# Normalized adjacency with residual and layer norm: x @ weight in its own row block, two held columns in row blocks 10 to 13

**Trace summary.** One profiled execution on the slowest core, in us unless ns is written; L12 is line 12 of the kernel. 1 busy time (PEld: TensorE's weight loads), 2 busy tenths in 40 slices (PEclk: granted clock), 3 DMA queues, 4 the chain that ended last, 5 costly groups with the idle time before them and its releaser, 6 DMA issues. The chain is left out here.

```text
span 946.7 us, 9116 instructions
## 1 busy us (share of the span) xinstructions
PE 808.7 (85%) x3200; PEld 585.5 (62%) x3200; DVE 775.7 (82%) x638; ACT 540.2 (57%) x608; POOL 80.4 (8%) x38
## 2 busy tenths in 40 slices
PE   0044567789988989999999999999999999999996
PEld 0022233334456667777777778878877888888774
DVE  5987767583865868678797989999999899999997
ACT  0000000001059596947878787767768688888885
POOL 0000000000000101001010101010110112222222
PEclk9987879899999999999999999999999999999998
DMA  8999999999999999999999999999999899999951
GB/s 360 421 423 421 422 421 421 421 421 420 420 418 396 420 398 421 417 421 420 412 423 419 420 423 422 421 422 422 420 415 396 324 417 419 418 417 419 419 211 45
DMA packets 61676, 378.28 MB, mean 400 GB/s; under 512 B 6848, under 2 KB 7232, under 8 KB 19008
## 3 DMA queue, kind: packets, MB, share of 16 engines
q1 hardware_dynamic: 53136, 362.63, 92.6%
q10 hardware_dynamic: 8496, 15.08, 4.3%
HBM read 369.82 MB, written 7.86 MB: 399 GB/s over the span
## 5 line engine op out<-in xcount | busy, mean ns | idle before, releaser
L536 DVE TENSOR_TENSOR tile_lo<-tile,tile_hi 128x2048 fp32r<-128x2048 f32 x202 | 457.1, 2287 | 66.8 <-ACT tile_hi L712 66.5
L712 ACT ACTIVATE tile_hi<-tile 128x2048 fp32r<-128x2048 f32 x202 | 380.3, 1910 | 100.7 <-DMA tile<-adj_t 41.5
L885 PE MATMUL acc<-tile_hi,factors 128*128 128x512 f32 x832 | 332.0, 399 | 8.4 <-ACT tile_hi L712 6.8
L886 PE MATMUL acc<-tile_hi,factors 128*128 128x512 f32 x832 | 326.2, 392 | 0.0
L890 PE MATMUL acc<-tile_lo,factors 128*128 128x512 f32 x808 | 220.2, 394 | 5.2 <-DVE tile_lo L536 4.7
L885 PEld LDWEIGHTS acc<-tile_hi,factors 128*128 128x128 f32 x832 | 157.4, 189 | 46.5 <-issue 12.7
L890 PEld LDWEIGHTS acc<-tile_lo,factors 128*128 128x128 f32 x808 | 150.7, 189 | 45.0 <-DVE tile_lo L536 14.4
L886 PEld LDWEIGHTS acc<-tile_hi,factors 128*128 128x128 f32 x832 | 157.4, 189 | 32.9 <-issue 1.2
L472 DVE TENSOR_TENSOR sums<-sums,tile 128x2048 f32<-128x2048 f32 x64 | 146.7, 2292 | 4.9 <-DMA tile<-adj_t 3.4
L873 PE MATMUL acc<-tile,scaled 128*128 128x512 f32 x240 | 113.9, 624 | 30.7 <-DMA tile<-adj_t 30.7
L686 ACT ACTIVATE scaled<-turned 128x508 f32<-128x508 f32 x16 | 9.4, 587 | 162.9 <-PE turned L841 162.9
(11 more groups left out here) (65 smaller groups left out, 342.0 us busy)
## 6 DMA issues: line engine op xcount, KB each, us to landing
tile<-adj_t SPq DMA_DIRECT2D x289, 1024.0 KB, 14.8
tile<-adj SPq DMA_DIRECT2D x20, 1024.0 KB, 12.5
tile_by_factors<-adj_t SPq DMA_DIRECT2D x16, 1024.0 KB, 21.9
tile_by_hi<-adj_t SPq DMA_DIRECT2D x8, 1024.0 KB, 24.2
xt_in<-x_t SPq DMA_DIRECT2D x16, 256.0 KB, 14.2
tile<-adj SPq DMA_DIRECT2D x8, 512.0 KB, 5.7
xt_in<-parked ACTq DMA_DIRECT2D x14, 256.0 KB, 10.2
tile<-adj SPq DMA_DIRECT2D x4, 768.0 KB, 12.4
```

The costliest lines, as they stand in the source:

```text
L536: nc.vector.tensor_tensor(tile_lo[slot_of[t, j]][:, :], tile(t, j), tile_hi[hi_of[n]][:, :].bitcast(f32), ALU.subtract).then_inc(lo_ready, 1)
L712: nc.scalar.activation(tile_hi[hi_of[n]][:, :], tile(t, j), ACT.Copy).then_inc(hi_ready, 1)
L885: nc.tensor.matmul(bank, lo, moving, start=(first and k == 0), stop=False, skip_group_check=again)
L886: mm = nc.tensor.matmul(bank, hi, moving, start=False, stop=False, skip_group_check=again)
```

**Timings so far.**

| | before |
|---|---|
| median of 3 runs | 949.48 us (947.2 to 952.12) |
| the profiled execution | 948.52 us, span 946.7 us |
| TensorE matmul busy | 808.7 us (85%) |
| VectorE busy | 775.7 us (82%) |
| ScalarE busy | 540.2 us (57%) |
| DMA | 378.28 MB, mean 400 GB/s |
| granted TensorE clock, mean | 0.963 |
| loads of 1 MB `tile<-adj_t` | 289 |

**Computes.**

```python
# x: (8192, 128), adj: (8192, 8192), weight: (128, 128), bias: (128,), all float32
deg = jnp.sum(adj, axis=1)
d = deg ** (-0.5)
d = jnp.where(jnp.isinf(d), 0.0, d)
adj_norm = d[:, None] * adj * d[None, :]
support = x @ weight
out = adj_norm @ support + bias
y = x + out
m = jnp.mean(y, axis=-1, keepdims=True)
v = jnp.var(y, axis=-1, keepdims=True)
return (y - m) / jnp.sqrt(v + 1e-5)
```

**Modification.**

`XW_IN` becomes empty, so that x @ weight of row blocks 10 to 15, made in steps 5 to 10 before, is made at the head of its own step, like that of all others. The lent buffers of these row blocks go back to x @ weight at steps 10, 12 and 14 instead of 5, 7 and 9. `REACH` is 2 instead of 1 in row blocks 10 to 13, so the tiles (10,12), (11,13), (12,14) and (13,15) stay in SBUF and aren't loaded a second time. Row block 13 then has no far columns: `FIRST_DONE` is 13 instead of 14, and 13 row blocks are parked instead of 14. The last line changes when VectorE adds the bias for the last row block.

```diff
-    REACH = [4,4,4,3,3,3,3,2,2,2,1,1,1,1,1,0]
+    REACH = [4,4,4,3,3,3,3,2,2,2,2,2,2,2,1,0]
 
     BY_ROWS = range(6,12)
 
-    XW_IN = {r: r - 5 for r in range(10, NT)}
+    XW_IN = {}
...
-                if n == last_steps_from[-1] - BIAS_BEFORE:
+                if n == max(last_steps_from[-1] - BIAS_BEFORE, last_steps_from[-2] + RESIDUAL):
                     add_bias(NT - 1)
```

**Effect.** Change in run time: -0.24%.

| | before | changed |
|---|---|---|
| median | 948.81 us (20 runs) | 946.79 us (20 runs) |
| ratio | | 0.9976, 95% interval 0.9966 to 0.9986 |
| the profiled execution | 948.52 us, span 946.7 us | 949.78 us, span 948.0 us |
| DMA | 378.28 MB | 373.57 MB |
| VectorE busy | 775.7 us | 779.7 us |

The change gains 0.24% by the ratio, 2.3 us, and 2.0 us between the medians; 5.5 us were forecast. The profiled execution of the changed kernel was the slowest of its 20 runs. So its trace is used for the length of single steps, never for the whole time.

What follows compares the result with a forecast made beforehand. The prediction took the DMA engines as the limit up to about 300 us, then both they and TensorE near their limits. About 4 us from the earlier part and 1.5 us from gaps gave 949.5 - 5.5 = 944 us, range 934 to 956.

Steps and rivals of the forecast that it cites:

- The sign: Whole kernel: predicted to become faster, with chances faster 0.47, same 0.31, slower 0.22.
- Saved loads give nothing directly where TensorE is the limit: Second half: four tile loads fewer, 10.0 us of DMA, bring no direct gain, since TensorE keeps all its products.
- 4 us from the earlier part: Steps 5 to 10: moving six x @ weight out takes 1.6 MB, 3.7 us, from the DMA-bound part; about 4 us gained.
- x @ weight at the head of later steps: Steps 10 to 15: x @ weight at their head was named as counting against the gain, without a size.
- 1.5 us from the gaps: Between 330 and 745 us: of together 14 us that TensorE still loses, about 1.5 us would be won.
- four products out of the last step: Last step: four products, 2.72 us of TensorE each, move from it into steps 13 to 16; none is removed.
- The strongest way to the slower side: Steps 12 to 15: held tiles leave too few buffers; a second dip, 5 us or more, makes 955 us; slower 0.22.

**Why the forecast gain was more than twice the measured one.**

The sign was right: 0.24% faster (946.79 against 948.81 us). The size was not. 5.5 us were forecast, of them 4 us from moving x @ weight out of a stretch limited by the DMA engines and 1.5 us from TensorE's gaps. Measured were 2.0 us between the medians, 2.3 us by the ratio. In what follows a step is the stretch between d of one row block and the next, and the last d is that of row block 15.

**Main cause.** The gain comes from the second held column in row blocks 10 to 13, and from the order of the work that it brings, not from the loads that it saves. The held column alone gives 0.30% (945.67 us, ratio 0.9970, 0.9958 to 0.9981). The kernel before, with the same four second loads cut to 1 KB and nothing else changed, gives nothing (ratio 0.9998, 0.9986 to 1.0011), though that takes 4.2 MB, 10 us, from the DMA engines. Holding the column moves three products, 2.72 us of TensorE each, from behind the last d into the three steps ahead of it. The two traces, of the held column alone and of the short loads, show what this costs and brings. Ahead of the last d the three steps take 117.5 instead of 110.8 us, 6.7 us more. Behind it the fourteenth of the 16 output row blocks gets its last scaling after 191.6 instead of 193.3 us, and the rest, in which TensorE now has no product left instead of three, takes 9.4 instead of 17.9 us. That is 3.6 us less from d of row block 12 on, and 2.8 us by the ratio of the runs. The 17.9 to 18.0 us without the held column and 9.4 us with it stand in all eight traces. That the saved loads are worth nothing is shown for the old order only. That the order brings the gain follows from this and from the sum; one parked row less belongs to the same part and was not tested apart.

**"Saved loads give nothing directly where TensorE is the limit."** Right, and shown by those four short loads: TensorE was busy 149.3 of 150 us between 750 and 900 us with 418 GB/s and with 396 GB/s. In the changed kernel the saved bytes became a deeper hole between 690 and 750 us (310 instead of 370 GB/s). The Trainium skill, in "Perfetto Trace Analysis", section "Optimization Strategies", puts the goal as keeping the matmul engine going and working on the engines that block it when it is idle; the trace agrees: here it wasn't idle (at most 0.7 us in 150 us), so less DMA bought no time.

**"4 us from the earlier part."** This is the step that failed. The prediction took the DMA engines as the limit up to 300 us. It named x @ weight at the head of later steps as a cost, but gave it no price, and that is the term that was missing. The credit is near the truth for one kernel: with x @ weight moved alone d of row block 10 came 3.0 us earlier (527.96 instead of 530.98 us). The cost isn't nothing. In the kernel before, TensorE has no idle time between 531 and 672 us (all of 44.8, 47.4 and 48.9 us in three steps), and with the 0.9 us of x @ weight in each of these steps they were 0.6, 1.0 and 0.9 us longer. At d of row block 13 only 0.4 us were left, and the move alone is worth 0.15% (947.14 us, 0.9975 to 0.9996), 1.4 us. Cutting the moved x loads to 2 KB changed nothing in this (d of row block 13 at 671.36 instead of 671.57 us): it is engine work that was moved to a dearer place, not the bytes. That more than 0.4 us remain at the end has to do with the trace of the kernel before, which takes 1.5 us longer from the last d to the end (212.7 us) than those of four other kernels that make the same products there (211.2 to 211.3 us). Against the trace of the four short loads, x @ weight moved alone is 3.7 us early at d of row block 10, 1.1 us at that of row block 13, and 1.1 us at the end.

**The two parts together.** On top of the held column the move brings nothing that can be measured (0.9976 with both, 0.9970 with the held column alone, and the intervals overlap). Its cost grows there. From d of row block 10 to that of 15 the kernel before takes 203.0 us and x @ weight moved alone 205.6 us, 2.6 us more; the held column alone takes 210.2 us and both together 215.7 us, 5.5 us more. Making x @ weight of row blocks 14 and 15 ahead again gave back 3.5 us of that in the trace, yet nothing in the median (946.67 us). The credit can't be seen in the changed kernel's trace either, where d of row block 10 comes at 531.26 us. With x @ weight moved alone it came at 527.96 us, and up to step 10 the two programs are the same. At d of row block 8 they already stand 3.2 us apart (437.63 and 434.40 us), which is chance between runs, so whether the changed kernel has the early gain in most of its runs stays open.

**"1.5 us from the gaps."** Too small as a number for the held column, which gave 2.8 us, and with the wrong reason. The gain isn't a gap closed by less DMA traffic, but a shorter end against a later last d. The prediction also moved four products out of the last step, into the steps 13 to 16; step 16 is the last step, so only three left it.

**The strongest way to the slower side**, too few buffers in steps 12 to 15 and a second dip of 5 us or more, did not occur at that size. With the held column alone the step that ends with d of row block 13 kept TensorE busy for all of its 50.55 us, and the next two were longer by 2.2 and 2.8 us, about one product of 2.72 us each. With both parts TensorE idled 3.3 us instead of 1.6 us in the step to the last d. That went when x @ weight of row blocks 14 and 15 was made ahead again (1.1 us), so part of such a dip is there, and it comes with the late x @ weight. Whether through its work or through the buffer that it lends for longer isn't told apart.

**What to carry to other kernels.**

When several resources are near their limits at once or in turn, price a moved piece of work at the place where it lands, on every engine that it uses, not only at the place that it leaves. Bytes saved where another engine is full only made a hole in the transfers here (310 instead of 370 GB/s); cutting just those loads short is a cheap test of what they are worth. Products moved across the point that releases the last work pay before it and earn behind it (6.7 us against 10.3 us here), so measure both sides. And before a difference of 3 us between two traces is given a cause, compare them where their programs are still the same: here two such stretches were 3.2 us apart.

**What the runs showed of the hardware.**

Two things were not expected. In the middle of the run the limits lie closer than the busy shares suggest: with 45 matmuls, 10.2 us, left out of the two steps that end with d of row blocks 12 and 13, these were shorter by 1.4 us in all, with VectorE at 45.45 of 47.4 us, 96%, and the DMA engines at 421 to 422 GB/s. A row that says TensorE is busy 47.39 of 47.39 us didn't mean that less work for TensorE shortens that step: it stayed at 47.41 us with 13 matmuls fewer. More work did lengthen it: with 0.9 us of x @ weight it took 48.4 us.

The DMA rate never went above 423 GB/s in any of the 40 slices of these eight traces. The Trainium skill, in "DMA: Bandwidth & Descriptors", section "Anatomy of one DMA — SWDGE (gpsimd) path", has bytes / 436e9 for the variable part of a transfer that GpSimd issues. No load here goes that way: SyncE issues these 1 MB loads, and the sustained rate of 421 GB/s is 3% below that figure.
